# Layer 0 and the norms: cosine products and low parts on VectorE, words unpacked one chunk ahead, down's first chunk beside up's last

## What was changed

The cosine products go from GpSimd to VectorE, and so do the odd low parts of xn in all four norms. The unpacking becomes a function of its own, and a chunk's successor is unpacked between the chunk's dequantisation and its low part. Down0's first chunk is loaded, spread and dequantised before the last chunk of up0 is worked on; its first loads wait for up0's slots to be read, not for the end of all of up0's low parts.

```diff
-        xn_done = [sig("xn_even_done", "dve"), sig("xn_odd_done", "pool")]
+        xn_done = [sig("xn_even_done", "dve"), sig("xn_odd_done", "dve")]
...
-        def dve_dequant(dve, s, i, j, parts):
+        def dve_unpack(dve, s, i, j, parts):
 
             dve.wait_ge(loaded[j].sem, loaded_count(s, i, j))
             for n, (r, c) in enumerate(parts):
                 v = nat[r, j, c].bitcast(I32)
                 ins = nc.vector.tensor_scalar(v, v, shift[r, 0:1], 15, ALU.logical_shift_right, ALU.bitwise_and)
             ins.then_inc(unpacked.sem, 1)
+
+        def dve_dequant(dve, s, i, j, parts):
+
             dve.wait_ge(unpacked.sem, s.un0 + i + 1)
             dve.wait_ge(turned.sem, s.turned0 + i + 1)
             dve.wait_ge(lo.sem, s.lo0 + before(i, 2))
...
             ins.then_inc(dequant.sem, 1)
+            if i + 1 < s.n:
+                dve_unpack(dve, s, i + 1, (i + 1) % SLOTS, parts_of(s, i + 1))
+            dve_lo(dve, s, i, j, parts)
...
             pool.wait_ge(scale_cut.sem, 2)
             pool_scale_part(pool)
-            for half in range(NH):
-                pool_low_x(pool, norm, half)
...
         def dve_low_x(dve, s, half):
-            for k in range(0, KT, 2):
-                low_x(dve, nc.vector, s, half, k)
-
-        def pool_low_x(pool, s, half):
-            for k in range(1, KT, 2):
-                low_x(pool, nc.gpsimd, s, half, k)
+            for k in range(KT):
+                low_x(dve, s, half, k)
...
             dve_scale_x(dve, s, 0)
-            low_x(dve, nc.vector, s, 0, 0)
+            low_x(dve, s, 0, 0)
+            low_x(dve, s, 0, 1)
             evacuate(3)
-            low_x(dve, nc.vector, s, 0, 2)
+            low_x(dve, s, 0, 2)
+            low_x(dve, s, 0, 3)
...
+            def down_ahead(left):
+                if left == 1:
+                    pe_down_ahead(pe, s.then, 0)
+
+            up_rounds(pe, s, ahead, work, opening, lead=LEAD - 1 if s.behind else LEAD_TURN, first=first,
+                      seam=down_ahead if s.then else seam_pe(pe, s))
...
+            def down_ahead(left):
+                if left == 1:
+                    act_hi(act, s.then, 0, 0, parts_of(s.then, 0))
...
+            def down_ahead(left):
+                if left == 1:
+                    dve_unpack(dve, s.then, 0, 0, parts_of(s.then, 0))
+                    dve_dequant(dve, s.then, 0, 0, parts_of(s.then, 0))
...
             def load(i, j, c):
-                sp_slot(sp, s, i)
+                if s.up and s.up.then is s and i < SLOTS:
+                    sp.wait_ge(centred.sem, s.up.cen0 + s.up.n - (s.up.n - 1 - i) % SLOTS)
+                else:
+                    sp_slot(sp, s, i)
...
+        def pe_down_ahead(pe, s, i):
+            c = s.chunks[i]
+            pe_spread(pe, s, i, i % SLOTS, [HOT["down"] + kt * P for kt in c["kts"]], c["cols"])
...
                 dve.wait_ge(step_a.sem, s.a0 + n + 1)
+                nc.vector.tensor_tensor(seqs(v), seqs(v), bcast(cst[:, C_COS0:C_COS0 + SEQ], 2), ALU.mult).then_inc(step_c.sem, 1)
                 nc.vector.tensor_tensor(seqs(rot), seqs(rot), bcast(cst[:, C_SIN0:C_SIN0 + SEQ], 2), ALU.mult)\
                   .then_inc(step_b.sem, 1)
...
-        def pool_piece(pool, s, n):
-
-            tile, half = PIECES[n]
-            pool.wait_ge(step_a.sem, s.a0 + n + 1)
-            v = seqs(heads0.tiles[tile][2][:, at(half)])
-            nc.gpsimd.tensor_tensor(v, v, bcast(cst[:, C_COS0:C_COS0 + SEQ], 2), ALU.mult).then_inc(step_c.sem, 1)
...
+        up0.then = down0
```

More of the change, by code:

```diff
@@ L901, in act_high_x, with low_x @@
                 nc.scalar.activation(xn_hi[:, k, at(half)], s.cen[:, k, at(half)], ACT.Copy).then_inc(step_e.sem, 1)
-        def low_x(eng, e, s, half, k):
-            eng.wait_ge(step_e.sem, s.e0 + KT * half + k + 1)
-            e.tensor_tensor(xn_lo[:, k, at(half)], s.cen[:, k, at(half)], xn_hi[:, k, at(half)].bitcast(F32), ALU.subtract)\
+        def low_x(dve, s, half, k):
+            dve.wait_ge(step_e.sem, s.e0 + KT * half + k + 1)
+            nc.vector.tensor_tensor(xn_lo[:, k, at(half)], s.cen[:, k, at(half)], xn_hi[:, k, at(half)].bitcast(F32), ALU.subtract)\
              .then_inc(xn_done[k % 2].sem, 1)
         def dve_low_x(dve, s, half):
-            for k in range(0, KT, 2):
-                low_x(dve, nc.vector, s, half, k)
-        def pool_low_x(pool, s, half):
-            for k in range(1, KT, 2):
-                low_x(pool, nc.gpsimd, s, half, k)
+            for k in range(KT):
+                low_x(dve, s, half, k)
         def pe_xn(pe, s, half, k):
@@ L969, in pool_close @@
                 pool_sum(pool, s, 1, k)
-            pool_low_x(pool, s, 0)
             pool_sum(pool, s, 1, KT - 1)
@@ L977, in plan_up @@
             s.nf, s.width, s.gate, s.up, s.h, s.sg, s.hf = nf, width, gate, up, h, sgf[:, 0], sgf[:, 1]
-            s.scales, s.behind = scales, None
+            s.scales, s.behind, s.then = scales, None, None
             s.half00 = half0.reserve(2 * nf)
@@ L1141, in ahead @@
                     pe_up_delta(pe, s, i, j, ft)
-            up_rounds(pe, s, ahead, work, opening, lead=LEAD - 1 if s.behind else LEAD_TURN, first=first, seam=seam_pe(pe, s))
+            def down_ahead(left):
[3 more added lines that the diff above has]
+                      seam=down_ahead if s.then else seam_pe(pe, s))
         def act_gate(act, s, half):
@@ L1190, in work @@
                         act_h(act, s, ft, half)
+            def down_ahead(left):
+                if left == 1:
+                    act_hi(act, s.then, 0, 0, parts_of(s.then, 0))
             up_rounds(act, s, lambda i, j, ft: act_hi(act, s, i, j, ALL), work, opening, first=first, pair=pair,
-                      seam=seam_act(act, s))
+                      seam=down_ahead if s.then else seam_act(act, s))
         def dve_gated(dve, s, half):
@@ L1231, in ahead @@
                     dve_dequant(dve, s, i, j, ALL)
-                    dve_lo(dve, s, i, j, ALL)
                     return
@@ L1248, in work @@
                     dve_gated(dve, s, half)
-            up_rounds(dve, s, ahead, work, opening, LEAD if s.tw is None else LEAD_TURN, first, pair, 1, seam_dve(dve, s))
+            def down_ahead(left):
+                if left == 1:
+                    dve_unpack(dve, s.then, 0, 0, parts_of(s.then, 0))
+                    dve_dequant(dve, s.then, 0, 0, parts_of(s.then, 0))
+            up_rounds(dve, s, ahead, work, opening, LEAD if s.tw is None else LEAD_TURN, first, pair, 1,
+                      down_ahead if s.then else seam_dve(dve, s))
         def pool_up_scale(pool, s, i, j, ft):
@@ L1264, in pool_up_first @@
             pool_up_scale(pool, s, 5, 1, 2)
-            pool_low_x(pool, s.norm, 1)
             pool.wait_ge(h_hi_done.sem, s.hhi0 + 2)
@@ L1375, in proj_order @@
         def proj_order(s, ahead, work, opening, lead=LEAD, seam=None):
-            for i in range(min(lead, s.n)) if opening else ():
+            for i in range(1 if s.up and s.up.then is s else 0, min(lead, s.n)) if opening else ():
                 ahead(i, i % SLOTS, s.chunks[i])
@@ L1389, in load @@
             def load(i, j, c):
-                sp_slot(sp, s, i)
+                if s.up and s.up.then is s and i < SLOTS:
+                    sp.wait_ge(centred.sem, s.up.cen0 + s.up.n - (s.up.n - 1 - i) % SLOTS)
+                else:
+                    sp_slot(sp, s, i)
                 for dst, src in c["loads"]:
                     sp.dma_start(dst(j), src).then_inc(loaded[j].sem, 16)
+            if opening and s.up and s.up.then is s:
+                load(0, 0, s.chunks[0])
             proj_order(s, load, lambda i, j, c: None, opening, LEAD_LOAD)
+        def pe_down_ahead(pe, s, i):
+            c = s.chunks[i]
+            pe_spread(pe, s, i, i % SLOTS, [HOT["down"] + kt * P for kt in c["kts"]], c["cols"])
         def pe_chunk_delta(pe, s, i):
@@ L1402, in ahead @@
                 if s.mode == "dequant":
-                    pe_spread(pe, s, i, j, [HOT["down"] + kt * P for kt in c["kts"]], c["cols"])
+                    pe_down_ahead(pe, s, i)
                 elif s.adapters:
@@ L1457, in ahead @@
                     dve_dequant(dve, s, i, j, c["parts"])
+                    return
                 dve_lo(dve, s, i, j, c["parts"])
@@ L1969, in dve_in0 @@
             dve.wait_ge(shift_in.sem, shift_in.count)
+            dve_unpack(dve, up, 0, 0, ALL)
             for j in range(LEAD):
                 dve_dequant(dve, up, j, j, ALL)
-                dve_lo(dve, up, j, j, ALL)
         def pool_in0(pool, s):
@@ L1977, in pool_in0 @@
             pool_scale_part(pool)
-            for n in range(4):
-                pool_piece(pool, s, n)
             piece_low(pool, nc.gpsimd, s, 1)
-            for n in range(4, 6):
-                pool_piece(pool, s, n)
         N_PIECES = len(PIECES)
@@ L2007, in pool_pair @@
         def pool_pair(pool, s, ft):
-            for n in rotated(ft):
```

(1 more changed line is left out.)

## The program it belongs to

```python
def _layernorm(x, axis=-1, eps=1e-05):
    m = jnp.mean(x, axis=axis, keepdims=True)
    v = jnp.var(x, axis=axis, keepdims=True)
    return (x - m) / jnp.sqrt(v + eps)
...
def _apply_rope(x, sin, cos):
    h = x.shape[-1]
    rot = jnp.concatenate([-x[..., h // 2:], x[..., :h // 2]], axis=-1)
    return x * cos + rot * sin
...
def _dequant(qweight, scales, qzeros, g_idx):
    shifts = jnp.arange(PACK, dtype=jnp.uint32) * BITS
    qw = qweight.astype(jnp.uint32)
    w = (qw[:, None, :] >> shifts[None, :, None] & MAXQ).reshape(-1, qweight.shape[1])
    ...
    s = scales[g_idx]
    return (w.astype(scales.dtype) - z[g_idx].astype(scales.dtype)) * s
...
h = jax.nn.silu(xf @ Wg) * (xf @ Wu)      # HID 512, INTER 1376
out = h @ Wd
```

## The kernel as it stood

| | |
|---|---|
| time, median of 3 runs | 2557.12 us (2554.77 to 2557.39) |
| the profiled execution's own time / its span | 2561.34 us / 2559.6 us |
| busy: TensorE, VectorE, ScalarE, GpSimd | 96%, 63%, 43%, 24% |
| VectorE busy in 160 to 180 us | 17.60 of 20 us |
| TensorE busy in 120 to 140 us / 240 to 260 us | 13.21 / 16.35 of 20 us |
| granted TensorE clock there | 0.95 / 0.91 |

### Its profile

How to read it: one execution, slowest core, us unless ns; L and a number is a source line. 1 busy time by engine, 2 the same in 40 slices (tenths; PEclk the granted TensorE clock), 3 DMA queues, 4 the chain that set the end, 5 groups by cost and what they waited for, 6 DMA issues and landing times. The chain is left out here.

```text
span 2559.6 us, 40914 instructions
## 1 busy us (share of the span) xinstructions
PE 2455.2 (96%) x14448; PEld 1962.8 (77%) x14448; DVE 1618.1 (63%) x2388; ACT 1102.4 (43%) x2158; POOL 618.3 (24%) x455
## 2 busy tenths in 40 slices
PE   5989999999989989999999999999999999999899
PEld 4767777778866668888888878888888877888666
DVE  5886567864477776545444467777777776543576
ACT  3322145443255533223333366666666653323453
POOL 3343110246321226124444400000000024430100
PEclk8999999999989999999999999999999999999999
DMA  2232164122332212234444332222222222322421
GB/s 86 62 101 83 52 122 88 31 38 43 57 89 59 48 28 42 45 98 140 148 148 143 125 114 87 83 90 90 68 75 86 66 44 39 53 46 33 102 63 37
DMA packets 406207, 195.33 MB, mean 76 GB/s; under 512 B 280393, under 2 KB 359729, under 8 KB 406079
## 3 DMA queue, kind: packets, MB, share of 16 engines
q1 hardware_dynamic: 404860, 191.53, 30.0%
q10 hardware_dynamic: 1218, 2.06, 0.3%
HBM read 129.85 MB, written 44.04 MB: 68 GB/s over the span
## 5 line engine op out<-in xcount | busy, mean ns | idle before, releaser
L603 PE MATMUL banks<-xn_hi,w_hi 128*128 128x512 f32 x1264 | 496.6, 393 | 12.9 <-ACT sgf L1146 10.0
L603 PE MATMUL banks<-xn_lo,w_hi 128*128 128x512 f32 x1264 | 493.1, 390 | 0.0
L603 PE MATMUL banks<-xn_hi,w_lo 128*128 128x512 f32 x1264 | 492.9, 390 | 0.0
L603 PEld LDWEIGHTS banks<-xn_hi,w_hi 128*128 128x128 f32 x1264 | 238.0, 188 | 64.4 <-DVE w_lo L591 10.4
L603 PEld LDWEIGHTS banks<-xn_hi,w_lo 128*128 128x128 f32 x1264 | 237.9, 188 | 49.7
L603 PEld LDWEIGHTS banks<-xn_lo,w_hi 128*128 128x128 f32 x1264 | 238.1, 188 | 48.4
L591 DVE TENSOR_TENSOR w_lo<-tw,w_hi 128x512 fp32r<-128x512 f32 (+2 forms) x136 | 117.0, 867 | 201.8 <-ACT w_hi L583 201.7
L2719 DVE TENSOR_SCALAR raw<-banks,cols 128x512 f32<-128x512 f32 x128 | 103.7, 810 | 180.3 <-ACT sq L2702 180.3
L2731 POOL TENSOR_TENSOR ssq<-ssq,sq 128x512 f32<-128x512 f32 x128 | 165.1, 1290 | 183.2 <-ACT sq L2702 183.2
L469 POOL TENSOR_TENSOR nat<-nat,wscale 128x512 f32<-128x512 f32 (+1 forms) x44 | 51.5, 1179 | 651.6 <-DMA nat<-in_L_ffn_w 651.4
L1258 POOL TENSOR_TENSOR h_lo<-sgf,h_hi 128x512 fp32r<-128x512 f32 (+1 forms) x94 | 128.1, 1367 | 288.8 <-ACT h_hi L1149 288.8
(11 more groups left out here) (302 smaller groups left out, 5831.5 us busy)
## 6 DMA issues: line engine op xcount, KB each, us to landing
qk_scratch<-raw SPq DMA_DIRECT2D x64, 512.0 KB, 3.0
qk_raw<-qk_scratch SPq DMA_DIRECT2D x64, 512.0 KB, 3.8
nat<-in_L_ffn_w SPq DMA_DIRECT2D x48, 256.0 KB
head_scratch<-stage SPq DMA_DIRECT2D x16, 512.0 KB, 3.2
st_qs<-st_hi SPq DMA_DIRECT2D x128, 64.0 KB, 2.1
nat<-in_L_attn_Wq SPq DMA_DIRECT2D x32, 256.0 KB
nat<-in_L_attn_Wk SPq DMA_DIRECT2D x32, 256.0 KB
nat<-in_L_attn_Wv SPq DMA_DIRECT2D x32, 256.0 KB
```

Source lines behind the costliest of these rows:

```text
L603: mm = nc.tensor.matmul(to[half][:, :], w[0:n, j, k * P:(k + 1) * P], r, start=first and k == 0 and x == 0, stop=last and k == len(rows) - ...
```

## Expected

VectorE was taken to hold up TensorE in layer 0's feed-forward; 8 (chunk waits) + 2 (clock) + 2.5 (seam) + 1 (its clock) + 0.5 (norms) = 14 us gave 2543 us, range 2536 to 2551.

## Timing with the edit

New time over old: 0.9977, so close to no change.

The changed kernel takes 2550.89 us (median of 16 runs, 2547.49 to 2556.17) against 2557.02 us (16 runs, 2552.33 to 2560.47): a ratio of 0.9977, 95% interval 0.9970 to 0.9985. That is 6.1 us faster, just inside the range's upper end of 2551 us and less than half of the 14 us that were forecast.

The account below looks back on a forecast made before the run.

Parts of the forecast that it names:

- VectorE, not ScalarE, holds TensorE up: Layer 0's feed-forward, 100 to 240 us: VectorE causes TensorE's 10.0 us of waits, though the profile names ScalarE.
- Unpacking fills VectorE's wait for the high part: Layer 0's feed-forward: unpacking a chunk ahead fills the 0.69 us in which VectorE waits for ScalarE.
- Both products on VectorE cost 2 x 0.70 us a piece: Layer 0's feed-forward: sine and cosine products on VectorE cost about 1.4 us a piece, no more than one contended product.
- A pair of chunks with two pieces falls from 16.5 to 13.5 us; pairs with one fit under TensorE's: VectorE's time per chunk pair in layer 0's feed-forward, against nearly 12 us of TensorE; one-piece pairs fit under that.
- The sum: Whole kernel: 8 + 2 + 2.5 + 1 + 0.5 = 14 us faster.
- 8 for chunks: Layer 0's feed-forward, 100 to 240 us: 8 of TensorE's 10.0 us in six waits come back.
- 2 for the clock there: Layer 0's feed-forward: about 2 us more from the granted clock, 0.88 in the 20 us after the long wait.
- 2.5 at the seam: Where the down stage opens: 2.5 of TensorE's 3.8 us of waiting come back.
- 1 for its clock: Where the down stage opens: 1 us from the granted clock.
- 0.5 in the norms: Norms: low parts contended, two on each of two engines, become four on one, nearly level; 0.5 us.
- The seam: From up to down: down's first chunk is ready when up ends; one wait stays, for the second chunk's dequantisation.
- The way to a slower kernel: GpSimd's low parts slow 16 cosine products to 1.53 us, sines stay slow: about 13 us late, 2570 us; slower 0.03.

## Review

### Why the prediction was right in direction and wrong in size

The main cause of the gain is the unpacking one chunk ahead. Put alone into the kernel before, it takes 2550.75 us, 0.9969 of before (0.9960 to 0.9978), as the whole change does with 2550.89; the change without it takes 2556.96 us, 0.9995 of before. On top of it the other parts brought nothing that can be measured: with the cosine products back on GpSimd the kernel takes 2547.31 us, and with down's first chunk no longer beside up's last 2550.93. The main cause of the shortfall is that VectorE's operations collide with what GpSimd still reads: with GpSimd writing zeros in place of subtracting, the kernel takes 2538.98 us.

- **VectorE, not ScalarE, holds TensorE up: right.** With GpSimd's reads taken out and ScalarE's work left as it was, VectorE's operations shortened and TensorE's waits for chunks fell from 5.5 to 1.1 us, though the profile kept naming ScalarE's gate.
- **Unpacking fills VectorE's wait for the high part: right in the main.** A chunk's wait of 0.69 us shrinks to 0.30, so it was not filled whole: by estimate 0.39 us a chunk. Where an unpacking meets GpSimd's work, more is gained. In the kernel before, one of 1.48 us stood ahead of the dequantisation and all of it counted; with early unpacking and the cosine products on GpSimd it takes 1.47 us in a slot where 0.48 + 0.30 us would pass anyway. In the changed kernel itself up's unpackings meet nothing of GpSimd's and take 0.48 us.
- **"Both products on VectorE cost 2 x 0.70 us a piece": this step failed.** The price was read from one sine product of 0.70 us that was taken to have no cosine product of GpSimd's beside it. The trace of before has one there, begun 0.05 us later, at 147.67, and stretched to 1.80 us: the two did collide, and GpSimd paid. Products alone do take 0.68 to 0.69 us; but GpSimd's low parts of h and of every other piece, which stay, were left out of the sum and stood only in the way to a slower kernel. Beside them the sine products took 1.02 us on average and the cosine products 0.87, 1.89 a piece, and the pieces' low parts 1.51. With GpSimd writing zeros in place of subtracting, all fell to 0.68 or 0.69 us and the kernel took 12 us less.
- **What the move was worth.** In the first 280 us VectorE's sine and cosine products, additions and unpackings of 128x512 together took 55.9 us in the kernel before, where GpSimd made the cosine products, and 53.4 in the changed one. With the early unpacking alone, and the cosine products still on GpSimd, they took 52.4. So what the move took off the sine products and the unpackings, the cosine products cost again.
- **"A pair of chunks with two pieces falls from 16.5 to 13.5 us; pairs with one fit under TensorE's": the first in part, the second not.** The longest pair took 16.96 us before (124.71 to 141.67) and 14.31 after (122.10 to 136.41). The five pairs with one piece after 149.33 took 12.46 us each, against 11.83 at which TensorE paces them, and only 0.13 below the 12.59 of before ((219.59 - 156.64) / 5). With the cosine products on GpSimd and early unpacking they are at 11.83. So the move of the cosine products gave back in these five pairs, at 0.63 us each, more than the 1.3 us that it gained in the pair ahead of them.
- **The sum.** The forecast of 14 us was 8 for chunks, 2 for the clock there, 2.5 at the seam, where up's chunks end and down's begin, 1 for its clock and 0.5 in the norms. Of the 8 us of waiting for chunks 4.5 came back. Of the 2 us for the clock 1.6 by estimate: the share missing in 120 to 160 us went from 0.05 + 0.12 to 0.09, times 20. Of 2.5 us at the seam, 1.1. Of 1 us for its clock none: 0.91 before and after. Of 0.5 us in the norms about none: TensorE's waits for their low parts went from 3.6 to 3.5 us in all. Together 7.2 us in place of 14, against 6.8 between the traces, in the part of layer 0 from the end of the query and key projection to the value projection, and 6.1 in the medians.
- **The seam: this step failed too.** The forecast saw that one wait stays, but took down's first words to be there when up ends. Their loads stood in the queue behind the store of the last rotated piece, which waits for GpSimd, and landed at 230.46 us, too late for VectorE to be done before up's last products. With the loads ahead of that store the wait at the seam was 1.2 us in place of 2.7 and the clock did not fall there; the kernel took 2546.92 us.
- **The way to a slower kernel** that was named, cosine products at 1.53 us while the sines stay slow, did not come: on average they took 0.87 and 1.02 us. Collisions took part of the gain, not all of it. That the time fell inside the range at all, by 0.1 us, is luck.

### What to carry to other kernels

When work moves from GpSimd to VectorE, price it by what GpSimd still runs beside it, not by one row of VectorE's that came out short: lay both engines' timelines over each other, before the move and after. An operation that must collide is cheapest in a slot where VectorE would wait anyway, as the unpacking here. And a chunk prepared early is only as early as its load: look what stands before it in the queue that issues it.

### What the runs showed of the hardware

A subtraction or product of 128x512 float32 with both operands in SBUF took VectorE 0.68 us alone and up to 1.79 us beside GpSimd's subtraction. It did not always pay: the sine product that began 0.05 us ahead of GpSimd's cosine product took 0.70 us, and GpSimd's 1.80 us in place of 1.29. Dequantisation's subtraction and product, which have one operand in PSUM, took 0.67 to 0.69 us in either place; at 158.21 in the kernel with the cosine products back on GpSimd, one took 0.67 us under a cosine product of GpSimd's. Beside GpSimd's zero writes (0.53 us each) nothing of VectorE grew. The Trainium skill says as much in "SBUF — State Buffer", "Who interferes with whom": a VectorE instruction with two SBUF inputs contends with a GpSimd instruction that reads SBUF, not with one that only writes it; this case's traces agree, by the 1.79 us beside subtractions and the 0.68 to 0.69 us beside zero writes.

The unpacking, one SBUF operand with a shift and a mask, also grew beside GpSimd's work, from 0.48 to 1.47 us. The same section of the Trainium skill says that such an operation can contend when it runs in a mode of two ports; the 1.47 us agree that it contends, and no run here shows the mode.

Not expected was how much hangs on small waits: in the run without GpSimd's reads the waits fell by 5.7 us and the time by 12, in good part because the granted clock stayed at 1.00. In the changed kernel it was 0.91 in two slices, with part of each at the lower of its two levels: matmuls followed each other at about 0.43 us in place of 0.23 from 120.2 to 123.6 us, behind a wait of 1.79 us, and from 236.2 to 239.6, behind one of 2.7 at the seam. A wait alone does not settle it: in the kernel before, matmuls ran on at 0.23 us behind one of 2.16 us that ended at 121.94.
